# Low-rank blocks of a two-layer network: the output's bias row as a product with ones, a second sum bank, and another order on VectorE

## The diff under test

In the low-rank blocks (`self.layer` is 1) the row is no longer added to x by VectorE. ScalarE writes its high part (rounded to fp32r) into a free piece of W, VectorE overwrites partitions 64 to 127 of that with the low part, and a stationary matrix with ones in rows 0 and 64 alone makes the product of the two sum high and low part: a fourth product closes each output tile. The down product's sum lies in bank 4 for the first half and in bank 7 for the second, and the output tiles take banks 5, 6, 5, 6, 4, 5, 6, 4. The low part of a transposed tile stands right behind the multiply in VectorE's program, ahead of additions, moments and apply; before, it stood behind them.

```diff
@@ -376,13 +376,21 @@
         pz_ready = sem("pz_ready")
         pz_hi = sem("pz_hi")
         pz_lo = sem("pz_lo")
-        RING, LNB, ZB, FIRST_Z = (0, 1, 2), 3, 4, 2
+        f_row_hi = sem("f_row_hi")
+        f_row_lo = sem("f_row_lo")
+        RING, LNB, ZB, FIRST_Z = (0, 1, 2), 3, (4, 7), 2
+        ROW_AT = 5
+
+
+        row_parts = chunk(W, G_CHUNKS - 1)[HI]
+        row_ones = chunk(W, G_CHUNKS - 1)[LO][:, 0:P]
+        REST = slice(P // 2, P)
 
         class FFN:
 
 
 
-            m_all, o_all, u_all, z_all = 0, 0, 0, 0
+            m_all, o_all, u_all, z_all, rows_all = 0, 0, 0, 0, 0
 
             def __init__(self, layer, w, h, ln0, next_tiles, x_before, row_n, first, own=(), beside=(),
                          needs=None, ahead=None, ahead_lo=None):
@@ -397,13 +405,15 @@
                 self.lag = 2 if layer else 1
                 self.early = next_tiles if layer else 4
                 self.late = list(range(self.early, 4))
-                self.out_banks = (4, 5, 6, 7) if layer == 0 else (5, 6, 7)
+                self.out_banks = (4, 5, 6, 7) if layer == 0 else (5, 6, 5, 6, 4, 5, 6, 4)
                 self.ln0, self.ln_next, self.row_n, self.first = ln0, ln0 + TILES, row_n, first
                 self.next_tiles = next_tiles
                 self.x_before = x_before
                 self.needs = needs
                 self.own = own
                 self.beside = beside
+                FFN.rows_all += 1 if layer else 0
+                self.rows_made = FFN.rows_all
 
             def gate_up(self, m, up, c):
                 if self.layer == 0:
@@ -425,6 +435,8 @@
 
             def added(self, t):
 
+                if self.layer:
+                    return self.x_before + 1 + t
                 return self.x_before + (5 if t < self.early else 9) + t
 
             def bank_of(self, o):
@@ -441,7 +453,7 @@
                     return []
                 return {0: [(self.z0, 0, FIRST_Z)],
                         self.M - 1: [(self.z0 + 1, 1, self.out_banks[0])],
-                        self.M + self.lag: [(self.z0 + 2, 0, ZB)]}.get(i, [])
+                        self.M + self.lag: [(self.z0 + 2, 0, ZB[0])]}.get(i, [])
 
             def tiles_out(self, i):
 
@@ -559,14 +571,17 @@
 
             def tensor_out(self, pe, k, t):
                 o = 4 * k + t
+                b = self.bank_of(self.o0 + o)
                 if t == 0:
                     pe.wait_ge(pz_lo, self.z0 + 2 + k + 1)
-                if o >= 3:
-                    pe.wait_ge(x_written, self.added(o - 3))
+                    pe.wait_ge(f_row_lo, self.rows_made)
+                if b in self.out_banks[:o]:
+                    pe.wait_ge(x_written, self.added(max(p for p in range(o) if self.out_banks[p] == b)))
                 at = F1_COLS - DIM
-                product(bank[self.bank_of(self.o0 + o)][:, :],
-                        lambda i: pz[i][:, k, t * P:(t + 1) * P],
-                        lambda i: self.w[i][:, at:at + DIM]).then_inc(f_out, 1)
+                product(bank[b][:, :], lambda i: pz[i][:, k, t * P:(t + 1) * P],
+                        lambda i: self.w[i][:, at:at + DIM], True, False)
+                nc.tensor.matmul(bank[b][:, :], row_ones, row_parts,
+                                 start=False, stop=True).then_inc(f_out, 1)
 
             def tensor_gate_up(self, pe, k, m):
                 q = self.m0 + k * self.M + m
@@ -617,9 +632,7 @@
                         if end:
                             last.then_inc(f_out, 1)
                 else:
-                    if first and k == 1:
-                        pe.wait_ge(pz_lo, self.z0 + 3)
-                    last = product(bank[ZB][:, :], self.down(m), lambda i: self.h[i][:, q % 2, :],
+                    last = product(bank[ZB[k]][:, :], self.down(m), lambda i: self.h[i][:, q % 2, :],
                                    first, end)
                     if end:
                         last.then_inc(pz_ready, 1)
@@ -659,8 +672,11 @@
                         ln_hi_part(act, n, LNB, xn_tile(t))
                     for st, j, dst in self.splits(i, 1):
                         st.split_hi(act, j, dst)
+                    if self.layer and i == ROW_AT:
+                        act.wait_ge(row_loaded, 16 * (self.row_n + 1))
+                        nc.scalar.copy(row_parts, row[:, :]).then_inc(f_row_hi, 1)
                 if self.layer:
-                    self.low_rank_hi(act, self.z0 + 3, 1, ZB)
+                    self.low_rank_hi(act, self.z0 + 3, 1, ZB[1])
 
             def low_rank_hi(self, act, z, slot, b):
                 act.wait_ge(pz_ready, z + 1)
@@ -681,7 +697,10 @@
                         part(dve, n, t % 2, x[:, t, :])
 
                 def add(t):
-                    dve.wait_ge(x_written, self.x_before + (4 if t < self.early else 8 + self.early))
+                    if self.layer:
+                        dve.wait_ge(x_written, self.x_before)
+                    else:
+                        dve.wait_ge(x_written, self.x_before + (4 if t < self.early else 8 + self.early))
                     dve.wait_ge(f_out, self.o0 + t + 1)
                     nc.vector.scalar_tensor_tensor(x[:, t, :], bank[self.bank_of(self.o0 + t)][:, :],
                                                    0.5, x[:, t, :], ALU.mult,
@@ -720,6 +739,8 @@
                         nc.vector.scalar_tensor_tensor(w, bank[RING[(2 * q + 1) % 3]][:, :],
                                                        self.bias(m, 1), w, ALU.add,
                                                        ALU.mult).then_inc(f_mul, 1)
+                    for n, t in self.ln_tiles(k, m - 3) if self.layer else []:
+                        ln_lo_part(dve, n, LNB, xn_tile(t))
                     for t in self.tiles_out(i):
                         add(t)
                     if self.layer:
@@ -727,20 +748,28 @@
                             normalise(n, t, (ln_moments,))
                         for n, t in self.ln_tiles(k, m - 1):
                             normalise(n, t, (ln_apply,))
-                    if M - 4 <= m < M:
+                    if self.layer and i == ROW_AT + 1:
+                        if self.rows_made == 1:
+                            nc.vector.tensor_tensor(row_ones, ident[:, 0:1].to_broadcast([P, P]),
+                                                    ident[:, P // 2:P // 2 + 1].to_broadcast([P, P]), ALU.add)
+                        dve.wait_ge(f_row_hi, self.rows_made)
+                        nc.vector.tensor_tensor(row_parts[REST, :], row[REST, :],
+                                                row_parts[REST, :].bitcast(F32),
+                                                ALU.subtract).then_inc(f_row_lo, 1)
+                    if not self.layer and M - 4 <= m < M:
                         t = 4 * k + m - (M - 4)
                         dve.wait_ge(row_loaded, 16 * (self.row_n + 1))
                         dve.wait_ge(ln_xn, self.ln0 + t + 1)
                         nc.vector.scalar_tensor_tensor(x[:, t, :], row[:, :], 0.5, x[:, t, :],
                                                        ALU.mult, ALU.add).then_inc(x_written, 1)
-                    for n, t in self.ln_tiles(k, m - 3) if self.layer else self.turns(i):
+                    for n, t in [] if self.layer else self.turns(i):
                         ln_lo_part(dve, n, LNB, xn_tile(t))
                     for n, t in [] if self.layer else self.all_turns(i + 1):
                         normalise(n, t, (ln_moments, ln_apply))
                 if self.layer:
                     for t in self.late_out(0):
                         add(t)
-                    self.low_rank_lo(dve, self.z0 + 3, 1, ZB)
+                    self.low_rank_lo(dve, self.z0 + 3, 1, ZB[1])
                     for t in self.late_out(1):
                         add(t)
                 if self.ahead_lo:
@@ -790,7 +819,7 @@
 
         X1 = 2 * TILES
         X2 = X1 + 1
-        X3, X4 = X2 + 2 * TILES, X2 + 4 * TILES
+        X3, X4 = X2 + 2 * TILES, X2 + 3 * TILES
         X5 = X4 + 1
 
         def first_low_rank(pe):
```

## The program it belongs to

```python
def _L1_ffn_ref(x, U1, V1, U2, V2, b1, b2):      # HIDDEN 512, INTER 1376, RANK 128
    P = jnp.einsum('bsh,hr->bsr', x, U1)
    H = jnp.einsum('bsr,rf->bsf', P, V1) + b1
    gate, up = (H[..., :INTER], H[..., INTER:])
    act = jax.nn.silu(gate) * up
    Z = jnp.einsum('bsi,ir->bsr', act, U2)
    out = jnp.einsum('bsr,rh->bsh', Z, V2) + b2
    return out
...
x = x + 0.5 * _L1_ffn_ref(_layernorm(x, axis=-1), ...)
x = x + _L1_attn_ref(_layernorm(x, axis=-1), ...)
x = x + 0.5 * _L1_ffn_ref(_layernorm(x, axis=-1), ...)
```

## Where the time went without the edit

| what | value |
|---|---|
| time, median of 3 runs | 1840.97 us |
| the profiled execution's time / its span | 1839.43 us / 1837.7 us |
| TensorE products, busy share of the span | 95% |
| VectorE / ScalarE / GpSimd, busy share | 61% / 59% / 51% |
| mean granted TensorE clock, share of full speed | 0.993 |
| row additions of a feed-forward block (L734) | 32, median 681 ns, longest 1771 ns |

### Its profile

How to read it: one execution, slowest core, us unless ns; L and a number is a source line. 1 busy time by engine, 2 the same in 40 slices (tenths; PEclk the granted TensorE clock), 3 DMA queues, 4 the chain that set the end, 5 groups by cost and what they waited for, 6 DMA issues and landing times.

```text
span 1837.7 us, 32143 instructions
## 1 busy us (share of the span) xinstructions
PE 1748.4 (95%) x11088; PEld 1518.9 (83%) x11088; DVE 1115.8 (61%) x3318; ACT 1086.4 (59%) x3075; POOL 928.8 (51%) x1170
## 2 busy tenths in 40 slices
PE   7989999999999999999999999999999988899788
PEld 6789999989998998999899999899878766566466
DVE  6665565466456556545645654664666777677657
ACT  3355566566456656556655665665552445777854
POOL 5455445555444555454554455554533446668740
PEclk9999999999999999999999999999999999999999
DMA  4300011012002001101200110120020120000001
GB/s 149 115 13 7 18 58 35 1 47 64 1 18 76 18 7 54 51 1 35 70 7 18 58 35 1 47 64 1 19 69 29 58 77 10 2 2 19 24 7 46
DMA packets 35424, 65.78 MB, mean 36 GB/s; under 512 B 4032, under 2 KB 4672, under 8 KB 35264
## 3 DMA queue, kind: packets, MB, share of 16 engines
q1 hardware_dynamic: 35264, 63.73, 11.2%
HBM read 61.62 MB, written 2.10 MB: 35 GB/s over the span
## 4 chain that ended last, share of the span: by engine, by line
PE 72%; DVE 8%; ACT 8%; issue 6%; POOL 4%; DMA 0%; POOLq 0%; SPq 0%; DVEq 0%; ACTq 0%
PE bank L362 56%; PE bank L1037 6%; PE bank L1024 4%; PE bank L1039 3%; ACT s L1151 2%; POOL s L1876 2%; ACT s L1645 1%; PE bank L1559 1%; PE bank L1588 1%; PE bank L1575 1%; POOL h L774 1%; DVE h L709 1%; DVE work L1256 1%; ACT pt L1638 1%; ACT W L258 1%
## 5 line engine op out<-in xcount | busy, mean ns | idle before, releaser
L362 PE MATMUL bank<-W,oT 128*128 128x512 f32 x1632 | 430.4, 400 | 0.0
L1362 POOL TENSOR_TENSOR qk<-work,qk 128x512 fp32r<-128x512 f32 (+1 forms) x160 | 192.5, 1203 | 430.6 <-ACT qk L1142 430.5
L362 PEld LDWEIGHTS bank<-W,oT 128*128 128x128 f32 x1632 | 288.7, 189 | 47.7
L1158 ACT COPY pt<-bank 128x384 f32<-128x384 f32 x256 | 122.1, 477 | 324.8 <-PE bank L1024 324.3
L1354 POOL TENSOR_TENSOR work<-work,table 128x512 f32<-128x512 f32 (+1 forms) x160 | 191.7, 1198 | 136.9 <-ACT work L1137 136.9
L1151 ACT ACTIVATE s<-s,neg_max 128x128 f32<-128x128 f32 (+1 forms) x512 | 227.6, 446 | 50.1 <-DVE neg_max L1270 48.9
L362 PE MATMUL bank<-W,xnA 128*128 128x320 f32 (+1 forms) x1056 | 188.3, 335 | 3.5 <-DVE xnA L347 2.9
L362 PEld LDWEIGHTS bank<-W,xnA 128*128 128x128 f32 x1056 | 167.8, 189 | 17.8 <-DVE xnA L347 4.7
L1247 DVE TENSOR_TENSOR work<-bank,table 128x512 f32<-128x512 f32 (+1 forms) x160 | 101.9, 637 | 129.2 <-ACT work L1137 129.2
L362 PE MATMUL bank<-qk 128*128 128x256 f32 (+1 forms) x768 | 166.1, 351 | 0.9 <-POOL qk L1362 0.9
L1290 DVE COPY lvv<-bank 128x320 f32<-128x320 f32 x128 | 62.9, 491 | 169.9 <-PE bank L362 169.6
(11 more groups left out here) (106 smaller groups left out, 3510.9 us busy)
## 6 DMA issues: line engine op xcount, KB each, us to landing
raw<-in_weights SPq DMA_DIRECT2D x215, 256.0 KB, 2.7
x<-in_x SPq DMA_DIRECT2D x8, 256.0 KB, 5.1
out<-x SPq DMA_DIRECT2D x8, 256.0 KB, 2.4
row<-in_bias_rows SPq DMA_DIRECT2D x5, 256.0 KB, 2.8
table<-in_constants SPq DMA_DIRECT2D x4, 240.0 KB, 3.2
b_qk<-in_bias_rows SPq DMA_DIRECT2D x1, 512.0 KB, 3.8
b_val<-in_bias_rows SPq DMA_DIRECT2D x1, 256.0 KB, 3.0
table<-in_constants SPq DMA_DIRECT2D x1, 66.0 KB, 2.4
```

The source lines that it names most:

```text
L362: last = nc.tensor.matmul(out_ap, lhs(i), rhs(j), start=start and k == 0, stop=stop and k == 2)
L1158: nc.scalar.copy(pt0[:, k, :], bank[PT][:, 0:3 * P]).then_inc(a_pt, 1)
L1362: nc.gpsimd.tensor_tensor(lo, work[:, 2 + s, st.columns(what)], hi.bitcast(F32), ALU.subtract).then_inc(a_rope_lo, 1)
```

## Expected

TensorE was taken to bound both low-rank blocks, idling mostly for VectorE. Of 13.1 us counted, 10.5 us recovered less 2.5 us for added products gave 8 us faster, 1833.0 us; 1827.5 to 1839.0 in 8 cases of 10.

## Timing with the edit

The edit hardly moved the run time (-0.38%).

The changed kernel took 1831.15 us (median of 5 runs, 1830.27 to 1837.67) against 1838.6 us before, taken beside it (5 runs, 1837.19 to 1842.41): a ratio of 0.9962, 95% interval 0.9946 to 0.9979. That is 7 us faster, between 4 and 10. The forecast started from the 1840.97 us of an earlier median of the same kernel.

What follows compares the result with a forecast made beforehand.

Steps and rivals of the forecast that it cites:

- TensorE waits for VectorE, and the row additions are why: Both low-rank blocks: TensorE idles mostly for VectorE; a 1.75 us row addition delays the low part, so transposes wait 3.12 us.
- Waits in the first half of each block, at a transpose and ahead of the low-rank product: 2.3 and 2.2 us: Recovered waits: 1.7 us (first block) and 1.6 us (second) at transposes, plus 0.6 us ahead of each block's low-rank product.
- 1.5 us around the second half's first down product: First block: 1.5 us recovered around the second half's first down product, where VectorE was late.
- 3.1 us at the late transposes of the first block and 2 us of clock given back: First block: a 3.1 us transpose wait removed, and about 2 us given back where the clock had dropped.
- 1.0 us near the first block's end: First block: 1.0 us of waits recovered near its end.
- 1.0 us from the second block's bank and a freer VectorE: Second block: 1.0 us recovered from the sum bank of its own and a freer VectorE.
- 2.5 us for 16 products, about 1 us of it at each block's end: Output tiles: 16 added products, 0.25 us each, 4.0 us at most, taken as 2.5; about 1 us lost per block end.
- Readings of the profile: Starting readings: low-rank blocks about 80 us each, TensorE busy 8.2 us in ten, a two-bank ring.
- an allowance of 2.6 us off the counted 13.1 us: Both blocks: chains behind freed waits (activation, multiply, low part) keep some, so 10.5 us taken of 13.1 us.
- The feared way to a slower end: Both blocks: TensorE paces, waits reappear for ScalarE and the two-bank ring, 4.0 us of products stay: 1844 us; slower: 0.05.

## Afterwards

### Why the prediction was right, and which of its terms were not

The main cause is VectorE freed of the row additions in the first low-rank block. The change took 7.45 us from the median (1838.6 to 1831.15 us; the ratio's interval allows 4 to 10 us); in the traces the first block (from 1436.3 to 1511.3 us before) became 5.0 us shorter and the second (from 1772.5 us to the end) 1.5 us. With the row product alone, without the second bank and the new order, they were already 5.0 us shorter together, 4.2 us of it in the first block. With the bank and the order but the row left on VectorE, the first block took 74.5 us against 75.0 before, and 70.0 with the whole change. Of the remaining 1.5 us, the bank gave 1.2 us on top of the row product, and the order 0.3 us. Taking the bank away beside the new order cost 2.4 us, but about 1 us of that is a lower clock in that trace. These parts are differences of one trace of each kernel. The medians of two kernels timed on one chip say the same of the row: 1835.05 us with it on VectorE (bank and order changed), 1831.05 us with the row product and the bank.

The forecast was 1833.0 us, 8 us faster than the 1840.97 us known for the kernel before: 10.5 us recovered from waits and clock, 2.5 us paid for the added products. With those products left out, the two blocks were 9.3 us shorter than before, and the products cost 2.8 us. Its steps:

- **TensorE waits for VectorE, and the row additions are why.** Right. The 1.75 us row addition stood ahead of a low part for which the transposes waited 3.12 us; after the change they waited 0.77 us. In the first block VectorE was busy 61.6 of 75.0 us before, 52.5 of 70.0 us after.
- **Waits in the first half of each block, at a transpose and ahead of the low-rank product: 2.3 and 2.2 us.** Right. The second half's low-rank product started 25.25 us into the first block before and 22.80 us after; in the second block 25.27 and 23.30 us. Gains of 2.45 and 2.0 us.
- **1.5 us around the second half's first down product.** Right in size: from that low-rank product to the first output tile 15.24 us before (1461.55 to 1476.79), 13.76 us after (1456.70 to 1470.46). But the wait itself fell only from 2.98 to 2.58 us: it moved from the down product to the output tile, since both need VectorE there. With one bank for both halves, beside row product and new order, it was 3.35 us.
- **3.1 us at the late transposes of the first block and 2 us of clock given back.** Over-sized, one of the two large misses of the sum. From the first output tile to those transposes 19.56 us became 17.75 us, 1.8 us less with two of the added products inside. The wait became 0.77 us, not zero, since apply then came last. From the transposes over the next nine products 3.69 us became 2.57 us (1496.35 to 1500.04, and 1488.21 to 1490.78), 1.1 us given back by the clock. At the other place it gave back next to nothing: six products behind the 2.58 us wait still took 2.59 us, where six behind the 2.98 us wait took 2.76 us. So 2.9 us came where 5.1 us was counted.
- **1.0 us near the first block's end.** This step failed, the other large miss. The last down product's wait for the low part of the hidden activations, 1.03 us behind a row addition, shrank to 0.15 us; but the down product ahead of it then waited 1.25 us for its own low part, which VectorE took 1.35 us for beside a GpSimd operation. The wait moved by one product. The rest of the block (from 1500.04 us before, 1490.78 us after) grew from 11.26 to 13.12 us with six more products in it, and without the added products it took 12.14 us: 0.9 us were lost where 1.0 us was to be gained.
- **1.0 us from the second block's bank and a freer VectorE.** The bank gave 0.6 us there: with one bank for both halves, beside row product and new order, that block took 64.3 us instead of 63.7. A freer VectorE gained less there than the products cost: with bank and order and the row additions kept it took 62.9 us, with the row product 63.7 us, and without the added products 62.3 us, so the freed time gave 0.6 us and the products cost 1.4 us.
- **2.5 us for 16 products, about 1 us of it at each block's end.** Right. Without them the blocks were 1.4 us shorter each, 2.8 us. From the last down product to the last addition the first block's end went from 6.17 to 7.09 us and the second's from 6.13 to 7.08 us, 0.9 us each. The additions were paced by VectorE before, 0.67 us each, and by four products after, 0.91 us.
- **Readings of the profile.** The blocks were taken as about 80 us each with TensorE busy 8.2 us in ten; between the marks they are 75.0 and 65.2 us, with 8.3 and 8.7 in ten. The ring of gate and up banks has three banks, not two. No term of the sum hangs on these.

So the total was near because the cost was sized well, and because an allowance of 2.6 us off the counted 13.1 us covered most of what did not come. That allowance was a judgement and not worked out from a row, so its fit is partly luck. The forecast for the blocks alone comes to 8 us against 6.5 us in their traces. The time came out 1.85 us below the forecast all the same, as the kernel before took 1838.6 us beside it and not 1840.97. The difference between the 6.5 us and the median's 7.45 us is within the spread outside the blocks: attention, with the same instructions, took 258.8 to 265.1 us over the traces, the shorter the higher its granted clock (0.98 to 0.94). Yet all six kernels with some part of the change also reached the first block earlier (1433.0 to 1434.6 us) than the two traces of before (1436.3 and 1435.6 us), with no changed instruction ahead of it; the cause of that stays open.

The feared way to a slower end was that the freed waits reappear, for ScalarE or the ring's banks, and leave only the products' cost. With the change TensorE's waits for ScalarE did not grow (0.6 us in the first block before, 0.5 us after). Waits did reappear, for VectorE, when the row stayed on it and only order and bank were changed. The transposes then waited 0.76 us, but the next down products waited 1.31 and 2.93 us.

### What to carry to other kernels

Where TensorE waits for an engine that is nearly full, changing the order of that engine's work can just move the wait to the next reader, as in the first block here; in the second, where VectorE had more room, order and bank alone gained 2.3 us (65.2 to 62.9 us). Taking work off the engine shortened the waits, and with the second bank in, the order then gave no more than 0.3 us. A bias row folded into the product as one more accumulating pass can be priced beforehand (here 2.8 us for 16 tiles, 0.18 us each). Do it where the elementwise engine is the one waited for, and leave it where that engine has room: here the first block gained 4.5 us by it on top of the other two parts, and the second lost 0.8 us. The two blocks run the same code, but in the first GpSimd works 36.6 us, in the second 12.4 us, and the eight row additions took 9.5 and 6.5 us of VectorE. That this is the reason for the difference is likely but not shown, as no run changed GpSimd's work. Price the passes at the end of a stage apart, because there little hides them.

### What the runs showed of the hardware

VectorE's operations with two SBUF operands took 0.68 to 0.69 us alone and up to 1.79 us when GpSimd worked on SBUF at the same time: the row addition 1.75 us at 1493.85 us before, and after the change the low part of the hidden activations 1.77 us at 1488.08 us, beside a run of GpSimd subtractions. The low part of a transposed tile, whose one operand is in PSUM, stayed at 0.68 us beside the same GpSimd work. The Trainium skill, SBUF — State Buffer, section SBUF: two separate sides, says that VectorE and GpSimd contend for one pair of ports, that a VectorE operation with two SBUF inputs needs it against a GpSimd operation that reads SBUF, and that the loser is blocked for the whole instruction; the trace agrees, with 1.1 us added to such an operation. So part of what the first block's row additions cost is this contention, and it also lengthened operations that the change left in place.

The clock after one and the same wait differed between executions: 12 products behind a 1.78 us wait took 4.25 us in one trace and 3.04 us in another, with a granted clock over those 5 us of 0.71 and 1.00. The Trainium skill, TensorE: Matmul & The Clock Gate, section What's actually happening, says that the gate's observation runs free of the kernel, so that the number of slow products varies from run to run; these eight traces agree, three with the slow stretch and five without.
